# A cross-attention and quantized FFN kernel: VectorE's order behind a W2 block and in the down projection

**Trace summary.** The page is one execution under the profiler, slowest core; times in us unless marked ns, Lnnn a source line. Parts: engine busy times, 40 slices in busy tenths (PEclk is TensorE's granted clock), DMA queues, the critical chain, the costliest instruction groups (busy, mean ns, idle before and its releaser), DMA issues. The chain is left out here.

```text
span 1444.1 us, 19987 instructions
## 1 busy us (share of the span) xinstructions
PE 1378.1 (95%) x6873; PEld 695.2 (48%) x6873; DVE 1111.6 (77%) x1731; ACT 514.3 (36%) x860; POOL 825.2 (57%) x701
## 2 busy tenths in 40 slices
PE   9999898999999999899999999999999899999998
PEld 8888853444444444344444444444444344444443
DVE  6897678878788787688888898898666894255666
ACT  5777643333333333222332222222233223333322
POOL 2567654756657657456655566655555355555554
PEclk9999999999999999999999999999999999999999
DMA  7488976696895976888878878776899743327683
GB/s 214 126 201 196 248 161 171 145 209 163 153 203 143 188 168 153 153 188 191 185 187 192 194 189 195 181 178 164 209 259 238 192 143 101 103 102 260 238 305 145
DMA packets 344003, 264.87 MB, mean 183 GB/s; under 512 B 277890, under 2 KB 290910, under 8 KB 343902
## 3 DMA queue, kind: packets, MB, share of 16 engines
q1 hardware_dynamic: 311918, 160.02, 49.2%
q10 hardware_dynamic: 31984, 103.57, 24.6%
HBM read 174.40 MB, written 46.14 MB: 153 GB/s over the span
## 5 line engine op out<-in xcount | busy, mean ns | idle before, releaser
L719 POOL TENSOR_TENSOR w<-wf,w 128x512 f16<-128x512 f32 x302 | 379.8, 1281 | 271.8 <-ACT w L919 271.8
L744 POOL TENSOR_TENSOR xT_a<-hbuf,xT_a 128x512 f16<-128x512 f32 x154 | 215.8, 1421 | 200.5 <-ACT xT_a L966 200.5
L919 ACT ACTIVATE w<-wf 128x512 f16<-128x512 f32 (+2 forms) x174 | 160.9, 941 | 432.0 <-PE bank L1183 296.2
L1181 PE MATMUL bank<-hbuf,w 128*128 128x512 f16 x604 | 229.7, 380 | 30.5 <-ACT tmp L977 14.3
L1291 PE MATMUL bank<-xT_a 128*128 128x512 f16 x616 | 234.3, 380 | 11.3 <-DVE hbuf L1606 5.8
L1181 PE MATMUL bank<-xT_a,w 128*128 128x512 f16 x604 | 229.5, 380 | 9.5 <-DVE tmp L1544 6.2
L1461 DVE SCALAR_TENSOR_TENSOR wf<-turned,sc 128x512 f32<-128x512 int16 x172 | 201.1, 1208 | 45.3 <-DMA sc<-s3T 26.7
L1292 PE MATMUL bank<-xT_a 128*128 128x512 f16 x616 | 234.2, 380 | 0.0
L1293 PE MATMUL bank<-xT_a 128*128 128x512 f16 x616 | 234.0, 380 | 0.0
L1182 PE MATMUL bank<-xT_a,w 128*128 128x512 f16 x604 | 229.6, 380 | 0.0
L1183 PE MATMUL bank<-hbuf,w 128*128 128x512 f16 x604 | 229.6, 380 | 0.0
(11 more groups left out here) (144 smaller groups left out, 1912.2 us busy)
## 6 DMA issues: line engine op xcount, KB each, us to landing
hbuf<-h_a ACTq DMA_DIRECT2D x44, 512.0 KB, 5.0
raw<-in_L_ffn_w_dram SPq DMA_DIRECT2D x84, 256.0 KB, 4.2
sc<-s1T ACTq DMA_DIRECT2D x84, 256.0 KB, 4.2
sc<-s3T ACTq DMA_DIRECT2D x84, 256.0 KB, 4.9
hbuf<-h_t ACTq DMA_DIRECT2D x33, 512.0 KB, 4.2
h_a<-hbuf SPq DMA_DIRECT2D x22, 512.0 KB, 3.4
h_b<-hbuf SPq DMA_DIRECT2D x22, 512.0 KB, 5.0
hbuf<-h_b ACTq DMA_DIRECT2D x22, 512.0 KB, 3.3
```

What stands on the lines that cost most here:

```text
L719: last = nc.gpsimd.tensor_tensor(w[:, j, 1, :], wf_part(part)[:, j], w[:, j, 0, :], ALU.subtract)
L744: last = nc.gpsimd.tensor_tensor(h[:, 1, tok], t_raw[:, q % 3, tok], h[:, 0, tok], ALU.subtract)
L919: nc.scalar.activation(w_part(n, part)[:, :, 0, :], wf_part(part), ACT.Copy).then_inc(s_hi[part], 1)
L1181: nc.tensor.matmul(dst, w_hi, x_hi, start=start, stop=False, skip_group_check=more)
```

**Starting point.**

- time, median of 3: 1447.59 us
- the profiled execution's own time: 1445.97 us
- its span: 1444.1 us
- mean granted TensorE clock: 0.994
- TensorE busy: 1378.1 us (95%)
- VectorE busy: 1111.6 us (77%)
- ScalarE busy: 514.3 us (36%)
- GpSimd busy: 825.2 us (57%)

**Task.**

```python
def dequant_q40(w, s, out_features, in_features):
    msb = w >> 4
    lsb = (w & 15 ^ 8) - 8
    g = jnp.concatenate([msb, lsb], axis=1).reshape(-1, GROUP)
    ...
def _L0_ffn_ref(x, w1, s1, w2, s2, w3, s3):
    ...
    a = jnp.einsum('bsd,hd->bsh', x, W1)
    b = jnp.einsum('bsd,hd->bsh', x, W3)
    h = jax.nn.silu(a) * b
    return jnp.einsum('bsh,dh->bsd', h, W2)
x = x + _L0_xattn_ref(_layernorm(x, axis=-1), ctx_4096, ctx_4096, ...)
x = x + _L0_ffn_ref(_layernorm(x, axis=-1), L0_ffn_w1, ...)
```

**Modification.** In `step(n)` of VectorE's program, for the even steps n = 24 to 40 (`behind`, each of them right after a step that had a block of W2), the last two operations of `combine_w(n + 1)` come behind `add_c12(n - 1)`, and the unpacking of the step's second block comes behind `add_t2(n)`. In the down projection `combine_2` runs three items ahead where it ran two, and stands behind the finished sums (`add_sum`); `w2_low(q + 1)` stands first in each item. SyncE issues the loads for the second sum's residuals two W2 blocks earlier. Three of the four pairs of x that are prepared during the first half start one step later.

```diff
-        PAIR_AT = (0, 5, 10, 15)
+        PAIR_AT = (1, 6, 11, 15)
...
-                if name == 2 * DUOS - 3:
+                if name == 2 * DUOS - 5:
                     for u in range(UNITS):
                         load_acc(SECOND, u)
...
+                behind = NT < n < NS - 3 and len(names) == 2
...
                     if n + 1 < NS:
-                        combine_w(n + 1)
+                        combine_w(n + 1, last=not behind)
                 if follows and not first(n - 1):
                     add_c12(n - 1)
-                if len(names) > 1:
+                if behind:
+                    combine_w(n + 1, first=False)
+                elif len(names) > 1:
                     unpack(place_of[names[1]])
                 if follows:
                     make_h(n - 1, 1)
...
                     make_h(n - 1, 0)
                     if not is_end(n):
                         add_t2(n)
+                    if behind:
+                        unpack(place_of[names[1]])
...
             for q in range(ITEMS):
                 s, j = divmod(q, DUOS)
-                if q + 1 < ITEMS and q < 2 * DUOS:
+                if q + 1 < ITEMS:
                     w2_low(q + 1)
...
-                if 0 <= q + 2 - SIXTH * DUOS < DUOS:
-                    combine_2(q + 2 - SIXTH * DUOS)
                 if SEVENTH * DUOS <= q + 2 < ITEMS:
                     subtract_t(q + 2)
                 for u in range(UNITS):
+                    if s != FIRST and j == DUOS - 1:
+                        add_sum(s, u)
+                if 0 <= q + 3 - SIXTH * DUOS < DUOS:
+                    combine_2(q + 3 - SIXTH * DUOS)
+                for u in range(UNITS):
                     if s in (THIRD, SEVENTH, FOURTH) and j == 4 + u // 2:
                         add_part(s, u)
-                if 2 * DUOS <= q < ITEMS - 1:
-                    w2_low(q + 1)
-                for u in range(UNITS):
-                    if s != FIRST and j == DUOS - 1:
-                        add_sum(s, u)
```

**Outcome.** The kernel now needs 0.89% less time.

| | before | after |
|---|---|---|
| time, median | 1448.11 us (4 runs, 1446.27 to 1449.05) | 1436.56 us (4 runs, 1431.38 to 1439.14) |
| the profiled execution's own time | 1445.97 us | 1431.38 us |
| its span | 1444.1 us | 1429.6 us |
| TensorE busy | 1378.1 us | 1376.5 us |
| VectorE busy | 1111.6 us | 1129.7 us |

The ratio is 0.9911, 95% interval 0.9888 to 0.9934: 0.9% faster, 11.5 us by the medians.

What follows compares the result with a forecast made beforehand. TensorE was taken to set the time in the changed stage, busy 64.15 of 70 us. Gains 12.4 + 1 + 4 + 0.5 + 1 = 19 us, less 2 for later transfers, 17: 1430.5 us, range 1424 to 1438.

Steps and rivals of the forecast that it cites:

- the stop for ScalarE's copy: Up projections' even steps: TensorE's 1.55 us stop vanishes as c12 comes 2.2 us earlier; eight steps give 12.4 us.
- the ninth: The ninth of the changed even steps, counted together with small stops: about 1 us gained.
- the stop for t2: Same steps: TensorE's 1.16 us wait for VectorE's sum t2 stays about 1.2 us; t2 gains nothing relative to TensorE.
- up to 3.2 us of VectorE's idle time: Next step: VectorE idles this long for ScalarE, hiding the moved unpacking of 1.39 us.
- the start of the third sum in down: Down: finished sums start about 4 us earlier, cutting TensorE's stops of 5.85 and 0.91 us; about 4 us gained.
- its own two terms: Third sum: sums about 4 us earlier, against a third combination of about 2.8 us ahead of W2's next low half.
- the later boundaries: Down's two later boundaries: the subtraction still stands ahead of the finished sums, so little changes; 0.5 us gained.
- the pairs of x: Pairs begin one step later, SyncE blocks less at the start, third and fourth crowd at step 15; 1 us gained.
- the stop of 4.13 us: A stop near 228 us that may shrink as SyncE blocks less at the start.
- 2 us would be lost to transfers that start later: Deduction from the summed gain of 19 us for transfers that now start later: 2 us, leaving 17.
- at worst 27 us: Late unpacking delays its transpose; VectorE's scaling stops TensorE some 3 us in each of nine steps: 1456 us; slower 0.05.

**Why the prediction was right, and where it was not.**

The main cause of the gain is the new order in the nine even steps behind a W2 block, as a whole. It alone, without the rest of the change, took 1432.0 us where the kernel before took 1448.4 (ratio 0.9892, interval 0.9870 to 0.9914), and the trace of the full change has 13.3 of its 14.5 us in that stretch. The measured time of the full change, 1436.6 us, is 0.9% below the kernel before (ratio 0.9911, 0.9888 to 0.9934). It lies 6 us above the 1430.5 us predicted, within its range of 1424 to 1438.

- **That the stop for ScalarE's copy would vanish, 1.55 us in eight steps (12.4 us) and 1 us in the ninth: held.** The sum c12 starts ahead of the last two combining operations, a pair of steps takes 37.94 us instead of 39.47, and the stretch is 13.3 us shorter against 13.4 counted (12.6 in the eight pairs, 0.7 ahead of them).
- **That the stop for t2 would stay at about 1.2 us: held**, at 1.18 us. The unpacking leaves the path (1.39 us) and two combining operations come in between c12 and the multiplications. The prediction hid the unpacking in up to 3.2 us of VectorE's idle time in the next step; in the steps concerned VectorE had waited 1.70 us for silu there (3.2 us stands only in step 42, outside of them), and that was enough. The prediction did not say how the halves depend on each other, and the runs did. With the unpacking alone moved the kernel took 1449.0 us (ratio 1.0002): its place became a wait of 1.46 us for silu. With c12 alone moved it took 1456.4 us (ratio 1.0064): t2's stop grew from 1.16 to 2.48 us, and TensorE's granted clock fell to 0.96 in the stretches after. The path is one chain through c12, copy, silu, two multiplications and t2; a gain at its head reaches TensorE in full only if nothing stays or is put in further down.
- **That the start of the third sum in down would gain 4 us: the mechanism held, the size did not, and its nearness is in part luck.** The prediction has the sums 4 us earlier and a third combination of 2.8 us ahead of the next low half, and still counts 4; its own two terms leave 1.2. The stops there went from 5.85 and 0.91 us to 1.41 and 3.53, 1.8 us less. Another 1.7 us came from TensorE's clock, which the prediction did not count: seven matmuls behind the stop of 5.85 us had started 0.43 us apart (granted clock 0.79 in that item), and none do in the trace of the full change (1.00). With a new stop of 0.62 us one sum earlier the stretch is 2.7 us shorter. In the kernels that had the same stop of 3.53 us and another order elsewhere, 8 and 13 matmuls at 0.43 us came behind it, so that the clock's share is not a sure gain.
- **That at the later boundaries the subtraction still stands ahead of the finished sums, so that little changes, 0.5 us gained: this step failed, and its sign was wrong.** It looked at the boundaries only, and the new order acts on every item of the last two sums. With the low half of W2 first, VectorE waits for ScalarE's conversions before it subtracts, and ScalarE needs the subtraction for its next conversions. This round took 5.41 us an item, 0.2 us longer than TensorE's own 5.2, and at the boundaries the sums came later: stops of 0.89 and 1.81 us, where the kernel before had none. From the second item of the third sum to the end the full change lost 2.0 us. With only that order put back in the full change the kernel took 1431.0 us instead of 1436.6 (ratio 0.9870 against 0.9911), and its last two sums were 4.9 us shorter in the trace. The whole down part, alone, was worth nothing: ratio 1.0007, interval 0.9987 to 1.0027.
- **That the pairs of x would gain 1 us: not found.** Alone they gave a ratio of 0.9993 (0.9980 to 1.0006), and the stop of 4.13 us that was to shrink stayed at 4.13.
- **That 2 us would be lost to transfers that start later, and at worst 27 us: not found.** VectorE's scaling (L1461) idled 31.8 us in total after the change, 45.3 before.

The slowness of the subtraction in that round has another engine in it. It took 2.17 us where it began in the middle of GpSimd's work, which lasted up to 1321.25, and 1.23 us in the kernel with the order put back, where it began at 1318.21, 0.24 us ahead of GpSimd. The Trainium skill, in "SBUF — State Buffer", section "SBUF: two separate sides", says that a VectorE instruction with two SBUF inputs and a GpSimd instruction that reads SBUF exclude each other for a whole instruction. The trace agrees: the subtraction began at 1320.16, GpSimd's operation ended at 1321.25, and 1.08 us later the subtraction was done. With a subtraction of 1.23 us the round would be 4.5 us (an estimate, 5.41 less 0.94), below TensorE's 5.2, so this collision seems part of why the round sets the pace; no run took it out alone. On the clock, the Trainium skill's "TensorE: Matmul & The Clock Gate", section "Part 1: The HAM clock gate (the "warmup" mystery)", gives 426.7 and 215.7 ns from start to start for 512 columns at the two levels; the traces show 0.43 and 0.216 us.

What stays open: the median of the full change (1436.6 us) lies 4.5 us above that of its steps' part alone (1432.0 us), while their traces stand the other way round (spans of 1429.6 and 1431.5 us); runs of one kernel scattered over 5 to 12 us. The intervals of the two ratios overlap, and no run separates the two. That the pairs are the reason was looked for and not found. The earlier loads of the second sum's residuals were never tried by themselves.

**What to carry to other kernels.**

When two stops of an engine are fed by one chain on other engines, follow the chain from its head to the last wait: moving one piece out shows nothing if the next wait fills the hole, and moving its head forward only moves the stop on. Before an operation that waits for another engine is put first in a loop, ask what that engine needs from the operations behind it: a round without the limiting engine can become the loop's period, and the stops at the edges don't tell of it. A stop that grows can cost more than its length through the clock, so look at the distances between the matmuls behind it too, also when two traces are compared.

**What the runs showed of the hardware.**

With c12 alone moved, TensorE, otherwise busy, had in the up projections eight stops of 2.31 to 2.48 us. Behind six of them seven or eight matmuls of 128x512 stood about 0.43 us apart instead of 0.216, 1.5 to 1.7 us lost each time; behind two, of 2.48 us both, none did. That cost this kernel 10 us that the sum of its stops does not show.

The same stop could go either way. A stop of 2.00 us (at 888.26) was followed by no such matmul in the kernel before, and one of 2.00 us at the same place by seven in the kernel with only the pairs of x moved. A stop of 3.53 us was followed by none in the full change, by eight with the subtraction's order put back, and by 13 with the down part alone. The stops of 1.18 us were never followed by any in these traces.

A VectorE subtraction of 128x1024 with both inputs in SBUF took 1.23 us when it began before GpSimd's instruction, and 2.17 us when it began 1.09 us before the end of GpSimd's.
